# Three shared result banks, input loaded transposed, softmax division moved to the middle stage, near bias of twelve heads multiplied on GpSimd

**Trace summary.** How to read it: one execution, slowest core, us unless ns; L and a number is a source line. 1 busy time by engine, 2 the same in 40 slices (tenths; PEclk the granted TensorE clock), 3 DMA queues, 4 the chain that set the end, 5 groups by cost and what they waited for, 6 DMA issues and landing times. The chain is left out here.

```text
span 1484.6 us, 25452 instructions
## 1 busy us (share of the span) xinstructions
PE 1271.6 (86%) x7732; PEld 878.9 (59%) x7733; DVE 799.3 (54%) x1905; ACT 578.6 (39%) x897; POOL 296.8 (20%) x270
## 2 busy tenths in 40 slices
PE   3588989888988888845999999868589999999895
PEld 2255555555555555524888888645366666666563
DVE  3757575656565656506777778643222222222477
ACT  1055555555555555631333322212223333333353
POOL 3020202020202020014111111017720000000375
PEclk9589999999999999976999999979889999999998
DMA  5413242333232323147022100027411212121364
GB/s 109 113 29 101 76 104 71 101 79 101 72 101 78 101 71 102 55 133 284 30 58 68 43 14 15 15 89 268 141 56 61 67 60 67 60 67 60 95 181 138
DMA packets 90845, 131.38 MB, mean 88 GB/s; under 512 B 15984, under 2 KB 64864, under 8 KB 90224
## 3 DMA queue, kind: packets, MB, share of 16 engines
q1 hardware_dynamic: 80304, 89.84, 21.9%
q0 software_dynamic: 10496, 40.97, 8.3%
HBM read 57.09 MB, written 39.85 MB: 65 GB/s over the span
## 5 line engine op out<-in xcount | busy, mean ns | idle before, releaser
L544 DVE TENSOR_REDUCE mx<-ps_mx 128x1 f32<-128x512 f32 x512 | 338.6, 685 | 136.8 <-PE ps_mx L398 134.8
L491 ACT ACTIVATE probs<-ps_sc 128x1024 f32<-128x1024 f32 x256 | 259.0, 1026 | 253.8 <-PE ps_sc L386 171.3
L398 PE MATMUL ps_mx<-km,qm 48*128 48x512 f32 x512 | 242.3, 499 | 43.6 <-DVE mx L544 40.2
L1572 PE MATMUL ps_up<-expert_w,xT 128*128 (+1 forms) x416 | 202.3, 610 | 12.8 <-ACT xT L1628 12.8
L1588 PE MATMUL ps_y<-expert_w,hT 128*128 (+1 forms) x832 | 202.4, 387 | 4.0 <-ACT hT L1640 4.0
L374 PE MATMUL ps_sc<-qs,ks 64*128 64x256 f32 x1024 | 184.6, 311 | 5.5 <-DMA qs<-mneg 5.5
L398 PEld LDWEIGHTS ps_mx<-km,qm 48*128 48x128 f32 x512 | 99.1, 195 | 148.0 <-DVE mx L544 119.5
L1588 PEld LDWEIGHTS ps_y<-expert_w,hT 128*128 128x128 f32 x832 | 153.9, 195 | 22.4 <-ACT hT L1640 4.5
L1724 DVE TENSOR_TENSOR pre<-ps_up,b 128x512 f32<-128x512 f32 x104 | 71.8, 691 | 149.4 <-PE ps_up L1572 146.8
L358 PE MATMUL ps_o<-probs,v 128*32 128x512 f32 x1024 | 139.2, 615 | 13.9 <-ACT oT L475 13.5
L374 PEld LDWEIGHTS ps_sc<-qs,ks 64*128 64x128 f32 x1024 | 122.5, 191 | 13.7 <-DMA qs<-mneg 6.0
(11 more groups left out here) (224 smaller groups left out, 1882.0 us busy)
## 6 DMA issues: line engine op xcount, KB each, us to landing
slots_scratch<-zeros POOLq DMA_DIRECT2D x8, 1152.0 KB, 6.9
xrow<-slots_scratch SPq DMA_DIRECT2D x72, 128.0 KB, 2.0
routed_scratch<-yrow SPq DMA_DIRECT2D x72, 128.0 KB, 1.7
qs<-qkhi SPq DMA_DIRECT2D x128, 64.0 KB, 2.2
ks<-qkhi SPq DMA_DIRECT2D x128, 64.0 KB, 2.2
expert_w<-in_rw_dram POOLq DMA_DIRECT2D x2, 4096.0 KB, 19.5
xin<-in_x_dram SPq DMA_DIRECT2D x8, 512.0 KB, 3.6
qm<-qkhi SPq DMA_DIRECT2D x64, 64.0 KB, 2.3
```

Source lines behind the costliest of these rows:

```text
L398: pe.matmul(ps_mx[:, e, :], qm[side(e):side(e) + SUB + HD, 2 * q + jj, P * qt:P * qt + P], km[side(e):side(e) + SUB + HD, 2 * q + jj, :], ...
L491: act.activation(probs[:, kt, f, :], ps_sc[:, 2 * f:2 * f + 2, :].rearrange("p a b -> p (a b)"), ACT.Exp).then_inc(exp_done, 1)
L544: dve.tensor_reduce(mx[:, q % 2, c:c + 1], ps_mx[:, e, :], AX.X, ALU.max, negate=True).then_inc(mx_done, 1)
L1572: m = pe.matmul(ps_up[:, par, :], xT[:, k, :], w1[:, e, k, :], start=k == 0, stop=k == KC - 1)
```

**Old kernel.**

- median of 3 runs: 1483.18 us (1482.98 to 1485.71)
- profiled execution: 1486.47 us, span 1484.6 us
- busy: PE, DVE, ACT, POOL: 1271.6, 799.3, 578.6, 296.8 us
- granted TensorE clock, whole span: 0.938
- PE busy from 300 to 380 us (attention): 70.18 of 80 us, clock 0.99
- PE busy from 800 to 860 us (middle stage): 57.87 of 60 us, clock 1.00

**Task.**

```python
n_heads = 16
qkv = (x @ Wqkv + bqkv).reshape(B, L, 3, n_heads, head_dim)
q, k, v = (qkv[:, :, 0], qkv[:, :, 1], qkv[:, :, 2])
scores = jnp.einsum('bqhd,bkhd->bhqk', q, k) / math.sqrt(head_dim)
bias = -jnp.abs(pos[None, :] - pos[:, None]).astype(jnp.float32)
scores = scores + slopes[None, :, None, None] * bias[None, None]
probs = jax.nn.softmax(scores, axis=-1)
out = jnp.einsum('bhqk,bkhd->bqhd', probs, v).reshape(B, L, D)
return out @ Wout + bout
...
x = _layernorm(x + _L0_attn_ref(x, ...), axis=-1)
x = _layernorm(x + _L0_ffn_ref(x, ...), axis=-1)
x = _layernorm(x + _L1_attn_ref(x, ...), axis=-1)
x = _layernorm(x + _L1_ffn_ref(x, ...), axis=-1)
```

**Patch.**

- The maxima and all jobs of TensorE take three banks in turn (`ROW`, `START`) in place of two banks and one.
- x is loaded transposed, so its transposes and ScalarE's copies of them go; ScalarE still makes the high part.
- The unnormalised output of each quad is stored as it stands (heads by tokens). The denominators of a batch are loaded back, inverted on VectorE in the next batch and stored; the middle stage loads output and inverses, and GpSimd multiplies them. The transposes of the output and of the middle stage's input go.
- The near bias stays on TensorE for the first quad alone. For the twelve other heads GpSimd multiplies the diagonal blocks of the exponentials by precomputed factors, ahead of the product with v, which now runs in even units and later.
- The projection jobs sit in other units, and the splits of q and k stand between GpSimd's multiplications.

```diff
-    (0, 1): [("v", 1)], (0, 2): [("mt", 0)], (0, 3): [("xt", 0)], (0, 4): [("xt", 1)],
-    (0, 5): [("ot", 0)], (0, 6): [("qk", 0)], (0, 7): [("qk", 1)],
-    (1, 2): [("mt", 0)], (1, 4): [("qk", 2)], (1, 5): [("ot", 0)], (1, 7): [("qk", 3)],
-    (2, 2): [("mt", 0)], (2, 3): [("v", 0)], (2, 5): [("ot", 0)],
-    (3, 2): [("mt", 0)], (3, 5): [("ot", 0)],
+    (0, 1): [("v", 1)], (0, 2): [("mt", 0)], (0, 7): [("qk", 0)],
+    (1, 0): [("qk", 1)], (1, 2): [("mt", 0)],
+    (2, 1): [("qk", 2)], (2, 2): [("mt", 0)], (2, 3): [("v", 0)], (2, 7): [("qk", 3)],
+    (3, 2): [("mt", 0)],
 }
-
-
-def attention_phase(nc, ctx, block_ctx, a, ident, y_dram, slots_dram, zero_done):
+X_SPLIT = (0, 5)
+RECIP = (1, 5)
+SPLITS = {(1, 0): (0, 1), (2, 1): (2,), (3, 0): (3,)}
+RING = 3
+ROW = [(qd, u, kind, arg) for qd in range(NQ) for u in range(UNITS)
+       for kind, arg in [("max", 0), ("max", 1)] + JOBS.get((qd, u), [])]
+START = ([(0, 0, "qk", w) for w in range(4)] + [(0, u, "max", e) for u in range(UNITS) for e in range(2)] + [(0, 0, "v", 0)]
+         + [(1, u, "max", e) for u in range(2) for e in range(2)] + [(0, 0, "mt", 0)]
+         + [(1, u, "max", e) for u in range(2, UNITS) for e in range(2)])
...
+        def o_store(t):
+            sp.wait_ge(o_copied, t + 1)
+            sp.dma_start(o_dram[bass.ds(t, 1), :, :], oT[:, :]).then_inc(o_out, 16)
+
+        def den_load(b):
+            sp.wait_ge(o_out, 16 * NQ * (b + 1))
+            dens = o_dram.rearrange("(b q) (j r) c -> b (q j) r c", q=NQ, r=VW)[b]
+            sp.dma_start(den[:, :], dens[:, HD, :].rearrange("h (s c) -> h s c", s=P // H)).then_inc(den_in, 16)
+
+        def rec_store(b):
+            sp.wait_ge(rec_done, b + 1)
+            sp.dma_start(rec_dram[b].rearrange("h (s c) -> (h s) c", s=P // H), rec[:, :]).then_inc(rec_out, 16)
...
-        def row(b, last):
+        def row(b, first, last):
+            if not last:
+                sp.wait_ge(full["v"], 2 * b + 2)
+                x_load(b + 1)
+            if not first:
+                o_store(NQ * b - 1)
             for q in range(1, NQ):
                 mrow_load(q, NQ * b + q)
                 if not last:
                     max_stack_loads(b + 1, q - 1, False)
                     stack_loads(b + 1, q - 1, False)
+                if not first and q == 1:
+                    den_load(b - 1)
+                if not first and q == 2:
+                    rec_store(b - 1)
+                if not first and q == 3:
+                    sp.wait_ge(rec_out, 16 * b)
+                o_store(NQ * b + q - 1)
             if not last:
                 mrow_load(0, NQ * b + 4)
                 max_stack_loads(b + 1, 3, False)
                 stack_loads(b + 1, 3, False)
 
...
+        def bend(b, q, kt):
+
+            f = kt // 2
+            pool.wait_ge(exp_done, 2 * KT * (NQ * b + q) + 2 * kt + f + 1)
+            cut = slice(P * (kt % 2), P * (kt % 2) + P)
+            block = probs[:, kt, f, :].rearrange("p (j c) -> p j c", j=QUAD)[:, :, cut]
+            pool.tensor_tensor(block, block, near_exp[:, q - 1, kt // 2, :, :], ALU.mult).then_inc(bent, 1)
+
         x_low(0)
         for w in range(4):
             split(0, w, True)
-        x_low(1)
-        for w in range(4):
-            split(1, w, False)
+        near_low()
         pool.wait_ge(cleared, 1)
-        clear_slots(0)
+        pool.wait_ge(near_exp_done, 1)
+
+        def row(b, first, last):
+            if not last:
+                x_low(b + 1)
+            for q in range(1, NQ):
+                for kt in range(KT):
+                    bend(b, q, kt)
+                    if not last:
+                        for w in SPLITS.get((q, kt), []):
+                            split(b + 1, w, False)
+            clear_slots(b)
...
+            if q:
+                pe.wait_ge(bent, KT * ((NQ - 1) * (t - q) // NQ + q - 1) + kt + 1 if isinstance(t, int)
+                           else (t - q) * (NQ - 1) + KT * (q - 1) + kt + 1)
...
-            on_diagonal = f == kt // 2
+            on_diagonal = q == 0 and f == kt // 2
...
+            def next_maxima(qd, u, e):
+                if present((qd, u, "max", e), last):
+                    row_bank_is_empty(pe, b, qd, u, "max", e, last)
+                    maxima(b + (qd + 2) // NQ, (qd + 2) % NQ, u, e, row_bank(qd, u, "max", e))
+
             for q in range(NQ):
                 t = NQ * b + q
                 for u in range(UNITS):
-                    if q < 2 or not last:
-                        maxima(b if q < 2 else b + 1, (q + 2) % NQ, u, 0, False)
+                    next_maxima(q, u, 0)
                     scores(b, q, u, first)
-                    if q < 2 or not last:
-                        maxima(b if q < 2 else b + 1, (q + 2) % NQ, u, 1, False)
-                    if u == 1 and not (first and q == 0):
-                        pv(t - 1, (q - 1) % NQ, KT - 1, False)
-                    elif u % 2 and u > 1:
-                        if u == 3 and q == 0:
+                    next_maxima(q, u, 1)
+                    if u in (0, 2) and not (first and q == 0):
+                        pv(t - 1, (q - 1) % NQ, KT - 2 + u // 2, False)
+                    elif u in (4, 6):
+                        if u == 4 and q == 0:
                             pe.wait_ge(free["v"], 2 * b + 1)
-                        if u == 3 and q == 2:
+                        if u == 4 and q == 2:
                             pe.wait_ge(free["v"], 2 * b + 2)
-                        pv(t, q, u // 2 - 1, first and q == 0)
-                    for kind, arg in jobs(q, u, first, last):
-                        was, m = before(q, u, b, first, last)
-                        pe.wait_ge(free[was], m + 1)
-                        if kind == "mt":
-                            arg = (q + 1) % 2
-                        job(kind, arg, job_index(kind, arg if kind != "mt" else 0, b, q))
+                        pv(t, q, u // 2 - 2, first and q == 0)
+                    for kind, arg in jobs(q, u, last):
+                        row_bank_is_empty(pe, b, q, u, kind, arg, last)
+                        job(kind, arg if kind != "mt" else (q + 1) % 2, job_index(kind, arg, b, q), row_bank(q, u, kind, arg))
...
+        def x_high(b):
+
+            act.wait_ge(x_in, 16 * (b + 1))
+            for k in range(KC):
+                act.copy(xhi[:, k, :], xT[:, k, :]).then_inc(xhi_done, 1)
...
+        for h in range(QUAD, H):
+            m = act.activation(near_exp[:, h // QUAD - 1, :, h % QUAD, :], near_tile[:, :, :], ACT.Exp, scale=ALIBI[h])
+        m.then_inc(near_exp_done, 1)
...
+                    if u == 3 and not (first and q == 0):
                         o_copy(NQ * b + q - 1, first and q == 1)
-                    for kind, arg in jobs(q, u, first, last):
-                        if kind == "xt":
-                            x_copy(arg, job_index(kind, arg, b, q))
-                        elif kind == "qk":
-                            qk_copy(arg, job_index(kind, arg, b, q))
+                    if (q, u) == X_SPLIT and not last:
+                        x_high(b + 1)
+                    for kind, arg in jobs(q, u, last):
+                        if kind == "qk":
+                            qk_copy(arg, job_index(kind, arg, b, q), row_bank(q, u, kind, arg))
...
+        def reciprocals(b):
+            dve.wait_ge(den_in, 16 * b)
+            dve.reciprocal(rec[:, :], den[:, :]).then_inc(rec_done, 1)
...
+                    if (q, u) == RECIP and not first:
+                        reciprocals(b)
...
-            sp.dma_start(y_in_sb[:, :, :], y_dram[b].rearrange("(i p) d -> p i d", p=P)).then_inc(y_in, 16)
+            heads = o_dram.rearrange("(b c q) (j r) t -> b c (q j) r t", b=B, c=KC, r=VW)[b]
+            inverse = rec_dram.rearrange("b (c h) (o t) -> b c h o t", c=KC, o=1)[b]
+            for c in range(KC):
+                sp.dma_start(oraw[:, c, :], heads[c][:, 0:HD, :]).then_inc(o_in, 16)
+                sp.dma_start(scale[:, c, :], inverse[c].to_broadcast((H // KC, HD, L))).then_inc(o_in, 16)
             sp.dma_start(x_in_sb[:, :, :], a["x"][b].rearrange("(i p) d -> p i d", p=P)).then_inc(x_in, 16)
...
             sp.dma_start(w_stage[k], a["w_qkv1"][:, k, :]).then_inc(weights_in, 16)
+        dens = o_dram.rearrange("(b q) (j r) c -> b (q j) r c", q=NQ, r=VW)[B - 1]
+        sp.dma_start(den[:, :], dens[:, HD, :].rearrange("h (s c) -> h s c", s=P // H)).then_inc(den_moved, 16)
...
-                sp.wait_ge(full["yT"], 2 * i + 2)
-                sp.sem_inc(y_is_free, 1)
+                sp.wait_ge(yT_done, i + 1)
+                sp.sem_inc(o_is_free, 1)
                 sp.wait_ge(xb_done["A"], i + 1)
                 load(i + 1)
+            if isinstance(i, int) and i == 2:
+                sp.wait_ge(rec_done, 1)
+                sp.dma_start(rec_dram[B - 1].rearrange("h (s c) -> (h s) c", s=P // H), rec[:, :]).then_inc(den_moved, 16)
+                sp.wait_ge(den_moved, 32)
...
```

(151 more changed lines are left out.)

224 lines of the change are left out of this document (103 added, 121 removed), and 2 rows, old and new, of the table FILLS.

**After the run.** New time over old: 1.039, so slower.

The changed kernel takes 1540.89 us (median of 4 runs, 1539.55 to 1541.59) against 1483.08 us: slower, ratio 1.039 with a 95% interval of 1.0367 to 1.0413. The span of the profiled execution grew from 1484.6 to 1539.4 us, by 54.8 us.

| | before | after | difference |
|---|---|---|---|
| start to the first exponential | 77.5 us | 64.7 us | -12.8 us |
| first exponential to the first load of the middle stage | 573.0 us | 615.5 us | +42.5 us |
| middle stage, to the experts' first transposes | 336.3 us | 360.9 us | +24.6 us |
| experts, to the end | 497.8 us | 498.3 us | +0.5 us |

The account below looks back on a forecast made before the run. TensorE bounded attention at 72.1 us a batch; with SyncE's queue serialising, 70 us. Savings of 14 us over seven batches, 12 last batch, 8 set-up and 8 middle stage sum to 42 us: likeliest 1441 us, range 1385 to 1484.

Parts of the forecast that it names:

- queue work of 52 us: Attention stage, SyncE's queue: stack copies and row of maxima about 47 us a batch, with loads and stores about 52 us.
- 18 us of waits: Attention stage, SyncE's queue: waits per batch that, added to 52 us of queue work, give 70 us a batch.
- two waits of about 6 us: SyncE's queue in attention: first stack copies start some 6 us into the second quad; the fourth split holds it about 6 us.
- The start of the chain: Attention, second quad: first stack copies some 6 us in, next row of maxima landing 14 us later, near 20 us.
- the sum: Attention stage: 52 us of queue work plus 18 us of waits give 70 us a batch, 2 us a batch saved.
- 8 us of gain: Middle stage: eight transposes less per batch save about 1 us each time, 8 us in all.
- its strongest rival: Attention: longer queue waits and TensorE's clock falling in new gaps, 78 us a batch, about 1500 us; slower given 0.12.
- The mechanism (the queue serialises): Attention, SyncE's queue: copies wait for later splits, and the row of maxima and the denominators' load wait behind them.
- the set-up: Set-up of the kernel: saves about 8 us.
- the near-bias matmuls: TensorE in attention: three quarters of 85.1 us busy in 320 removed; 5 us a batch estimated, 11 us with transposes.
- The last batch: Attention stage, last batch, which has no copies: saves about 12 us.

**Why the prediction was wrong.**

**The main cause.** The changed kernel is slower, 1540.89 against 1483.08 us, because SyncE issues its copies in program order and the change placed the projections, with the splits of q and k on GpSimd, later: the third by five units and the fourth by eight, a whole quad. The copies that build the operand stacks of the next batch wait for these splits, and loads that an engine needs at once stand behind them. TensorE stood idle 9.18 us at a batch's start for its row of maxima (which the softmax subtracts from the scores), behind the copies that the fourth split held up, and VectorE 7.25 us for the denominators, behind those that the second held up. A batch grew from 73.4 to 80.0 us on the mean. With the third and fourth projection back in the second quad, and all else as changed, the kernel took 1456.03 us, 2.0% less than the kernel before, and its attention stage 529.3 us in place of 615.5 (573.0 before). With the projections as changed, but the rows of maxima issued from ScalarE's queue and the denominators loaded first, the kernel took 1432.28 us. The second cause is the middle stage, 24.6 us longer: its new loads met the load of the expert weights. With that load in the ninth iteration as well, the kernel took 1415.79 us, and the stage was back at 336.1 us.

**The step that failed: the size of the queue's waits.** The prediction said that queue work of 52 us and 18 us of waits make a batch of 70 us. The work was nearly right, 53.6 us. The waits were 26.3 us, which with the work makes the 79.9 of the batch that was read. The prediction named two waits of about 6 us and did not say what makes up the rest of the 18. Measured were 10.9 us for the second split (the queue began to wait 5.1 us before the second quad began), 8.8 us for the fourth, 5.0 us for the output that a store writes, which was not named, and 1.7 us before the input load. A sum of this kind is also no forecast by itself, since the work and the waits of a queue add up to the batch in any kernel: before the change the queue stood still 22.8 us a batch, and TensorE waited for rows of maxima only 5.5 us in the whole execution. What counts is what stands behind a wait.

The start of the chain was as forecast: the first copies began 5.8 us into the second quad (said: 6), the row after them was issued at 17.8 us (to land near 20), and the third quad's first scores began at 20.7 us. What the sum did not hold:

- After each gap TensorE ran at a lower granted clock: 5.0 us at 0.50, which is the 1.2 GHz level, and 7.7 us at 0.56. Eight products with v took 1.93 us there and 1.07 us at clock 1.00. As TensorE was busy throughout, an estimate from these windows is 2.5 and 3.4 us, some 6 us a batch; no run tried the clock by itself.
- The row of maxima behind the fourth split's copies was issued at 374.52 us, and the scores that need it began at 381.36, 6.8 us later. From 372 to 381 us the DMA engines were 73% busy, also with the zeros that GpSimd writes at a batch's end; how much of it is theirs was not tried apart.
- The first quad of a batch took 19.6 us (302.22 to 321.83 us), where a quarter of a batch of 70 us would be 17.5. In it VectorE waited 3 to 4 us to write v (4.05 us in the next batch), until the products with the old v, moved to later units, had run.

Where the sum gained 2 us a batch, 6.6 us were lost; over seven batches the difference is some 60 us. The middle stage adds 33 us (8 us of gain forecast, 24.6 us lost). Together that is 93 of the 100 us between 1441 and 1540.89. The prediction had named longer waits and a falling clock as its strongest rival, at 78 us a batch and about 1500 us; it gave it too small a chance.

The Trainium skill, "DMA: Bandwidth & Descriptors", section "Anatomy of one DMA — SWDGE (gpsimd) path", says that a semaphore wait happens on the issuing sequencer before dispatch, not in the DMA engines. The trace agrees for SyncE's queue: it issued nothing from 354.69 to 363.46 us, while it waited for one split.

**The step that was missing: the middle stage.** The prediction put 8 us of gain there, for eight transposes less per batch. Nothing was gained: its steady iterations took 34.43 us before and 34.42 us after. TensorE was shown busy 57.87 of 60 us there, yet transposes could go without the iteration getting shorter; what sets its pace no run tried. And a batch's load, which had been two transfers, became five, and in the second batch the first of them was issued 2.0 us ahead of the expert weights, where it had been 6.2 us. GpSimd waited 31.3 us for them, and the second product with w_out began 39.9 us after the first, in place of 16.1. When the weights were moved two iterations on, a wait of 32.95 us came back right behind them, in the fifth batch.

**What was right.** The mechanism (the queue serialises) and the set-up (said: 8 us less, measured 12.8 us less). TensorE's own work did fall as said: the near-bias matmuls took 19.8 us in 320 us in place of 85.1. The last batch gained less than said (12 us): the attention stage grew by 42.5 us where seven batches of 6.6 us more would be 46, so about 4 us, an estimate from the mean batches.

**What was not the main cause.** GpSimd's multiplications took 1.28 us each and stand ahead of the splits. Without them, their part of the result left out, the kernel took 1510.73 us: 30 us less, and still slower than before. VectorE's wait for the denominators alone cost little: with that load first, the kernel took 1541.02 us, as TensorE then waited for the third quad's row of maxima, behind the same copies.

**What to carry to other kernels.**

Before work is moved off the busiest engine, list for each DMA queue what stands in it in program order, what each entry waits for, and who waits for what stands behind; a producer that is moved later holds up every later entry, needed or not. When two waits end behind the same copies, undo the copies' wait or take both loads out from behind it, not one of the two. A bulk prefetch wants a place behind the last small load that something waits for, and a load that is cut into more pieces may slip behind its start.

**What the runs showed of the hardware that was not expected.**

- Gaps of 7 and 9 us were followed by 5 us and more at a granted clock of 0.50 to 0.56, from 1.00 before them; with the gaps gone (rows of maxima from ScalarE's queue) the mean clock over 240 us of attention rose from 0.86 to 0.93.
- Small loads beside a bulk load took as long as the bulk: 512 KB landed after 33.5 us, while 8 MB of weights took 26.5 us; with the weights moved to the ninth iteration such a load of the second batch took 8.4 us. From 698 to 735 us of the changed kernel the weights' queue moved 640 packets of 14.8 KB on average (9.50 MB), the other 1076 of 1.5 KB (1.57 MB). The Trainium skill, "DMA: Bandwidth & Descriptors", section "Queues, rings and completion order", says that each DMA engine takes turns between its queues packet by packet. If its packets are those that the profile counts, equal turns would move the small loads at about a tenth of the bulk's rate, an estimate from the two packet sizes; the rows fit it, but no run here varied the packet size, so it is not shown.
